# Spreading the weight maxima of experts 1 to 7 by two transfers through DRAM instead of a TensorE product

## What was changed

The maxima of the matrices 3 to 23 (experts 1 to 7) no longer go over TensorE. The queue of SyncE stores the column `am[:, n]` (128 partitions x 4 bytes) to a DRAM tensor, waits for the store, and loads the 128 values back to every partition of a new tile `am_rows` (128 x 512 bytes). VectorE reduces that tile in place of the PSUM bank. The spread products, and the waits that kept bank 7 free for them, are gone from TensorE's program; the maxima of expert 0 are spread as before.

```diff
+        am_rows = sb("am_rows", [P, P])
+        am_kept = nc.dram_tensor("am_kept", [NW, P], F32, kind="Internal").ap()
...
             for n in range(3, NW):
                 load_raw(n)
+
+                sp.wait_ge(am_ready, n + 1)
+                sp.dma_start(am_kept[n].rearrange("(p a) -> p a", a=1), am[:, n:n + 1]).then_inc(am_stored, 16)
+                sp.wait_ge(am_stored, 16 * (n - 2))
+                if n > 3:
+                    sp.wait_ge(w_scaling, 5 * n - 4)
+                sp.dma_start(am_rows[:], am_kept[n].partition_broadcast(P)).then_inc(am_loaded, 16)
...
             def weights_spread_read(n):
-                dve.wait_ge(am_spread, n + 1)
-                nc.vector.tensor_reduce(am_all[:, n:n + 1], ps_max(n), AX.X, ALU.max).then_inc(w_scaling, 1)
+                if n < 3:
+                    dve.wait_ge(am_spread, n + 1)
+                    nc.vector.tensor_reduce(am_all[:, n:n + 1], ps_max, AX.X, ALU.max).then_inc(w_scaling, 1)
+                else:
+                    dve.wait_ge(am_loaded, 16 * (n - 2))
+                    nc.vector.tensor_reduce(am_all[:, n:n + 1], am_rows[:], AX.X, ALU.max).then_inc(w_scaling, 1)
...
                 since(pe, combined, s * 8 + t - 3)
-                n = weights_in(2 * s + 2 + t // 4)
-                if t % 4 == 3 and n is not None:
-                    pe.wait_ge(w_scaling, 5 * n + 1)
                 pe.wait_ge(hl_ready, (2 * s + 1) * 4 + 3 + j)
...
             def spread_maximum(n):
 
-                q = 4 * (n // 3) + (-2, -1, 0)[n % 3]
-                if q == 2:
-                    pe.wait_ge(logits_ready, NB)
-                if q > 2:
-                    pe.wait_ge(combined, (q - 1) // 2 * 8 - 8 + (q - 1) % 2 * 4 + 4)
                 pe.wait_ge(am_ready, n + 1)
                 since(pe, w_scaling, 5 * n - 4)
-                nc.tensor.matmul(ps_max(n), am[:, n:n + 1].broadcast_to([P, P]), ident[:], start=True, stop=True) \
+                nc.tensor.matmul(ps_max, am[:, n:n + 1].broadcast_to([P, P]), ident[:], start=True, stop=True) \
                     .then_inc(am_spread, 1)
...
             pe.wait_ge(xt_ready, NB * 2)
+            pe.wait_ge(logits_ready, NB)
             for q in range(2, UNITS):
                 s, i = q // 2 - 1, q % 2
                 products1(q)
-                n = weights_in(q)
-                if n is not None and q > 2:
-                    spread_maximum(n)
                 products6(q)
-                if q == 2:
-                    spread_maximum(n)
                 down(s, i * 4)
```

More of the change, by code:

```diff
@@ L196, in build @@
         ps_max_router = bank[6][:, P:2 * P]
-        def ps_max(n):
-            return bank[6 if n < 3 else 7][:, 0:P]
+        ps_max = bank[6][:, 0:P]
         ps_g, ps_u = [bank[0], bank[1]], [bank[2], bank[6]]
@@ L283, in build @@
         am_spread = sem("am_spread")
+        am_stored = sem("am_stored")
+        am_loaded = sem("am_loaded")
         w_scaling = sem("w_scaling")
```

## The computation

```python
x = x + tanh(g_xattn[0]) * xattn(layernorm(x), ctx_2048, ...)
x = x + tanh(g_ffn[0]) * ffn(layernorm(x), Wg, Wu, Wd, Wr, temperature)

# ffn: Wg, Wu, Wd are 8 x 512 x 512
weights = golden_weights(x, Wr, temperature)         # tokens x 8
gate = einsum('btd,edf->betf', x, Wg)
up = einsum('btd,edf->betf', x, Wu)
h = silu(gate) * up
e_out = einsum('betf,efd->betd', h, Wd)
out = einsum('bte,betd->btd', weights, e_out)
```

## Baseline

| | before |
|---|---|
| time, median of 3 runs | 1110.09 us (1109.16 to 1112.37) |
| the profiled execution: its time, its span | 1113.88 us, 1111.9 us |
| TensorE busy (products) | 1076.5 us, 97% |
| VectorE / ScalarE / GpSimd busy | 646.9 / 427.7 / 491.6 us |
| granted clock of TensorE, mean | 0.992 |
| TensorE's waits from 270 us on | 3.3 us, one time, for `slot_l` of GpSimd |
| spread products (line 1540), whole kernel | 48 instructions for 24 products, median 275 ns |
| transfers | 39.68 MB, mean 36 GB/s |

### Its profile

One profiled execution on the slowest core, in us unless ns is written; L12 is line 12 of the kernel. 1 busy time (PEld: TensorE's weight loads), 2 busy tenths in 40 slices (PEclk: granted clock), 3 DMA queues, 4 the chain that ended last, 5 costly groups with the idle time before them and its releaser, 6 DMA issues.

```text
span 1111.9 us, 13633 instructions
## 1 busy us (share of the span) xinstructions
PE 1076.5 (97%) x5034; PEld 511.7 (46%) x5034; DVE 646.9 (58%) x1108; ACT 427.7 (38%) x636; POOL 491.6 (44%) x460
## 2 busy tenths in 40 slices
PE   7999997989999999999999999999999999999998
PEld 3556553434444444444444444444444444444443
DVE  3779767777645554556455545564555555554442
ACT  3577864444324432343243423432233323331220
POOL 3269984556316531554145522553166315631110
PEclk9999998999999999999999999999999999999998
DMA  5222100111101110011101110111011101100112
GB/s 175 72 76 76 35 23 1 39 39 38 39 1 39 31 45 1 3 36 42 35 1 38 39 38 1 39 38 38 1 38 38 39 1 38 38 1 1 39 38 76
DMA packets 22065, 39.68 MB, mean 36 GB/s; under 512 B 2672, under 2 KB 3312, under 8 KB 22000
## 3 DMA queue, kind: packets, MB, share of 16 engines
q1 hardware_dynamic: 20864, 38.29, 10.4%
q10 hardware_dynamic: 1136, 0.53, 0.2%
HBM read 34.62 MB, written 4.19 MB: 35 GB/s over the span
## 4 chain that ended last, share of the span: by engine, by line
PE 84%; DVE 8%; issue 3%; POOL 3%; ACT 2%; DMA 1%; SPq 0%; DVEq 0%; POOLq 0%; ACTq 0%
PE bank L1364 16%; PE bank L1367 16%; PE bank L1366 16%; PE bank L1432 10%; PE bank L1433 10%; PE bank L1434 10%; PE bank L1482 1%; PE bank L1446 1%; PE bank L1529 1%; POOL xl L457 1%; PE bank L1442 1%; PE bank L1471 1%; DVE nmax L970 1%; PE bank L1493 1%; DMA out_bc<-in_L_xattn_out_b_dram 1%
## 5 line engine op out<-in xcount | busy, mean ns | idle before, releaser
L1364 PE MATMUL bank<-xh,wset 128*128 128x512 f16 x896 | 339.7, 379 | 5.5 <-DVE tiles L999 2.6
L1367 PE MATMUL bank<-xh,wset 128*128 128x512 f16 x896 | 339.6, 379 | 0.0
L1366 PE MATMUL bank<-xl,wset 128*128 128x512 f16 x896 | 339.6, 379 | 0.0
L509 POOL TENSOR_TENSOR slot_l<-tiles,slot_h 128x512 f16<-128x512 f32 x128 | 148.0, 1157 | 424.0 <-ACT slot_h L680 423.9
L680 ACT CAST slot_h<-tiles 128x512 f16<-128x512 f32 x128 | 79.1, 618 | 396.1 <-PE bank L1434 164.5
L1432 PE MATMUL bank<-wset,slot_h 128*128 128x512 f16 x512 | 195.3, 381 | 3.3 <-POOL slot_l L509 3.3
L1433 PE MATMUL bank<-wset,slot_h 128*128 128x512 f16 x512 | 195.3, 381 | 0.0
L1434 PE MATMUL bank<-wset,slot_l 128*128 128x512 f16 x512 | 195.1, 381 | 0.0
L1297 DVE SCALAR_TENSOR_TENSOR acc<-bank,coef,acc 128x512 f32<-128x512 f32 x128 | 95.6, 750 | 160.7 <-PE bank L1434 159.4
L999 DVE TENSOR_TENSOR tiles<-bank,tiles 128x512 f32<-128x512 f32 x160 | 110.3, 689 | 82.0 <-PE bank L1367 44.6
L1002 DVE SCALAR_TENSOR_TENSOR tiles<-bank,h_scale,tiles 128x512 f32<-128x512 f32 x160 | 119.5, 747 | 57.8 <-PE bank L1367 57.8
(11 more groups left out here) (166 smaller groups left out, 1133.2 us busy)
## 6 DMA issues: line engine op xcount, KB each, us to landing
raw<-in_L_ffn_Wg_dram SPq DMA_DIRECT2D x8, 1024.0 KB, 5.2
raw<-in_L_ffn_Wu_dram SPq DMA_DIRECT2D x8, 1024.0 KB, 5.1
raw<-in_L_ffn_Wd_dram SPq DMA_DIRECT2D x8, 1024.0 KB, 5.1
acc<-in_x_dram SPq DMA_DIRECT2D x8, 512.0 KB, 5.0
out_dram<-acc SPq DMA_DIRECT2D x16, 256.0 KB, 2.0
tiles<-in_ctx_dram SPq DMA_DIRECT2D x7, 512.0 KB, 3.7
tiles<-in_ctx_dram ACTq DMA_DIRECT2D x1, 512.0 KB, 3.9
wset<-in_L_xattn_ln_gamma_dram SPq DMA_DIRECT2D x1, 256.0 KB, 3.9
```

The costliest lines, as they stand in the source:

```text
L509: nc.gpsimd.tensor_tensor(slot_l[:, o], of, slot_h[:, o], ALU.subtract).then_inc(hl_ready, 1)
L1364: nc.tensor.matmul(ps[:], a, xh[:, form_x, k, tok], start=(fresh and k == 0), stop=False, skip_group_check=True)
L1366: nc.tensor.matmul(ps[:], a, xl[:, form_x, k, tok], start=False, stop=False, skip_group_check=True)
L1367: last = nc.tensor.matmul(ps[:], b, xh[:, form_x, k, tok], start=False, stop=(k == 1), skip_group_check=True)
```

## Expected

TensorE was taken to bound the kernel from 270 us on; with the read staying hidden, the whole 4.6 us of removed products would show: 1110.1 - 4.6 = 1105.5 us, range 1103.5 to 1109.5 us.

## Timing with the edit

Run time went up by 2.7%.

The changed kernel takes 1139.81 us (median of 4 runs, 1139.62 to 1141.21); the kernel before takes 1111.23 us beside it (4 runs). The ratio is 1.0273, 95% interval 1.0254 to 1.0293: 28.6 us slower. The profiled execution took 1139.91 us with a span of 1138.0 us. The granted clock of TensorE hardly moved in the mean, 0.994 against 0.992.

The account below looks back on a forecast made before the run.

Parts of the forecast that it names:

- What leaves TensorE: On TensorE from 270 us: 21 spread products of 0.22 us leave, 4.6 us, with nothing taking their place.
- The size of the two transfers: Between maximum and VectorE's read: 2 to 2.5 us per transfer, about 5 us with signals, inside 6.8 us of room.
- The tolerance for a late read: After VectorE's read: lateness absorbed by 1.84 or 0.87 us idle; TensorE needs the hidden product about 7 us later.
- The opposite case: Transfers take 7 us each, GpSimd's hidden-tile residuals come 1 us late at 21 down products: 1126 us; chance of slower 0.10.

## Review

### Why the prediction was wrong

The forecast was 1105.5 us, 4.6 us faster; the kernel took 1139.81 us, 28.6 us slower.

- **What leaves TensorE: right.** The forecast was 21 spread products of 0.22 us, 4.6 us. With the same transfers, but the load issued without waiting for the store (it then brings the maxima of the matrix before), the kernel took 1104.08 us against 1108.26 us for the kernel before: 4.2 us.
- **The size of the two transfers: the step that failed.** The prediction put 2 to 2.5 us on each, about 5 us with half a microsecond for signals, so that the read would stay hidden inside the 6.8 us that VectorE's order leaves between the end of the maximum and the read. The store takes 7.1 us and the load behind it 4.7 us, and 12.0 us pass from maximum to read; the signals take about 0.1 us of that. The error was in the reading of two rows. Loads of four bytes per partition had taken 6.6 us in the opening, and this was put down to the crowded queue; the store of the same form takes 7.1 us on an empty one. The 2.0 us came from a store of 256 KB, which has another form.
- **The tolerance for a late read: wrong as well.** The prediction looked at what VectorE does next (some idle time, then work on the hidden tiles that TensorE needs only 7 us later). There it was nearly right: VectorE's waits at the read, 99.8 us in all, cost little by themselves, for with 91.3 us of them still there and GpSimd's splitting of two of three matrices shortened the kernel took 1111.95 us. It overlooked that the single raw buffer closes a loop from load to maximum, read, scale, split and the next load.
- **The main cause of the slowdown** is that this loop grew from about 26 us to 31.2 us (two matrices of one expert) and passed the 28.45 us that TensorE takes for one unit of products, in which one matrix has to be prepared. The next matrix lands late, VectorE waits for it (28.4 us in all) ahead of a sum that TensorE needs, and GpSimd's parts come late; TensorE loses 4.9 us per expert in the mean and gets back 0.65 us for the three products. The distance of successive experts went from 114.6 to 118.9 us, which over seven experts is an estimate of 30 us; 28.6 us were measured. Two runs show it from both sides: with the load issued at once, so that the read is not late, 1104.08 us; with the late read kept and the loop shortened by 3.3 and 2.2 us, as GpSimd left out low parts of the weights, 1111.95 us, both against 1108.26 us for the kernel before.
- **The opposite case** in the prediction (7 us per transfer, 1126 us) had the store nearly right, the load too long, and the path partly: it saw GpSimd sliding, not the reload of the raw buffer. It priced late low parts of the hidden tiles from GpSimd at 1 us for 21 down products; the trace has TensorE waiting for them 0.47 us, once per expert.

The Trainium skill, page "DMA: Bandwidth & Descriptors", section "Anatomy of one DMA — SWDGE (gpsimd) path", gives about 2.0 us of fixed cost for a transfer that GpSimd issues. Taken over to SyncE's queue, where these transfers are issued, that figure would make two of them an estimated 4 us, inside the room. The trace here shows 7.1 and 4.7 us, and the measurement decides. The same section says that the fixed cost is mostly completion and that this can take surprisingly long "especially when the write target is HBM". With that the trace agrees for the store: the store's bytes moved about 1 us after its issue, and the dependent load was issued 7.2 us after the store.

### What to carry to other kernels

Before a step is replaced by one of longer latency, add up the whole loop that runs through it, back to the buffer that it frees, and compare it with the period of the engine that sets the time; slack at the next reader alone is not the answer. Price a transfer by a row of the same form (bytes per partition, direction), and give a chain of two transfers both full latencies. Where a buffer is single, a late step is paid again at its reload, and an in-order engine passes it on to work that has nothing to do with it.

### What the runs showed of the hardware

The transfers between 341 and 353 us of the changed kernel, in 40 slices of 0.3 us (DMA share in tenths, then GB/s), show that a store can take 7 us with hardly any moving of data:

```profile
DMA  0002000000000000000000000000000000011110
GB/s 0 0 0 2 0 0 0 0 0 0 0 0 0 0 0 0 0 0 0 0 0 0 0 0 0 0 0 0 0 0 0 0 0 0 31 43 46 46 38 15
```

The store, issued at 341.20 us, moves its 512 bytes at about 342 us, and then nothing moves until 351.2 us: the completion comes 6 us after the bytes. The load, issued at 348.41 us, moves data only 2.8 us later, though nothing else is on the queues. The same load takes 4.7 us here; with the load issued at once it takes 2.8 us, moves its first bytes about 1 us after its issue, reads a row stored long before and stands ahead of the store. Whether the pieces of four bytes make the store slow, and what delays the load behind a store, was not tried.

TensorE's granted clock fell to 0.50 for some 3.5 us after three idle stretches of about 2.45 us in the run with the maximum moved, and did not fall after three others of 2.2 to 2.45 us. The 3.3 us wait near the end, which every kernel here has, ended with the clock at 0.50 in the profiled executions of the kernel before (for some 6.5 us), of the one with the load issued at once and of the one with the maximum moved, and with the clock at 1.00 in the changed kernel and the one with the shortened loop. What decides it stays open.
